# Minus the maximum of a cross-attention pair: put into the score banks by a broadcast transfer and ScalarE copies instead of ones products

## Chip, cores and metric

The kernel runs on one core of a Trainium2 chip. The metric is the device time of one execution in microseconds (us), lower is better; three executions of the kernel before were timed. All inputs and outputs are fp32.

## What is computed

One transformer block over 8 batch elements of 256 tokens with 128 features: self-attention, cross-attention over a context of 1601 rows of 96 features, and a gated feed-forward layer, each after a layer norm and with a residual sum. There are 16 heads of 64.

```python
def _attention(x, cond, wq, wk, wv, wo, bo):
    q = (x @ wq).reshape(B, Sq, N_HEADS, D_HEAD)
    k = (cond @ wk).reshape(B, Sk, N_HEADS, D_HEAD)
    v = (cond @ wv).reshape(B, Sk, N_HEADS, D_HEAD)
    attn = jnp.einsum('bqhd,bkhd->bhqk', q, k) * D_HEAD ** (-0.5)
    attn = jax.nn.softmax(attn, axis=-1)
    out = jnp.einsum('bhqk,bkhd->bqhd', attn, v).reshape(B, Sq, N_HEADS * D_HEAD)
    return out @ wo + bo
h = _layernorm(x, g1, b1);  x = _attention(h, h, wq1, wk1, wv1, wo1, bo1) + x
h = _layernorm(x, g2, b2);  x = _attention(h, cond, wq2, wk2, wv2, wo2, bo2) + x
h = _layernorm(x, g3, b3)
a, gate = jnp.split(h @ w_ff1 + b_ff1, 2, axis=-1)
return a * jax.nn.gelu(gate, approximate=False) @ w_ff2 + b_ff2 + x
```

## The kernel before

Everything stays in the core's own memory (SBUF) once loaded. Two heads are worked on together as a pair: 2 heads x 256 queries = 512 columns (`W`), one bank of the accumulator memory (PSUM). There are 8 pairs a batch element and so 64 cross pairs, numbered `g` = 0 to 63. The context is cut into 13 tiles of 128 keys (`CT`), and the cross stage is a loop over pairs and, in each, over tiles `t` = 0 to 12. Each engine has its own program written out in this order; they meet at semaphores. In step `t` of a pair:

- TensorE computes the scores of the tile three ahead (`LEAD_PE`), then side work (`plan`), then the values of tile `t` (`values`, lines 1630 to 1633). In step 10 it therefore starts on tile 0 of the next pair.
- ScalarE takes the exponentials of the tile two ahead (`LEAD_ACT`; lines 868 and 869, the same bank twice: in fp32 and rounded), then side work. At step 8 that is tile 10, at step 10 tile 12.
- VectorE takes the rest `p_lo` of the tile one ahead (line 1164), then the maxima of the pair after next (line 1145).

Products are made from high and low parts in a rounded fp32 format (`fp32r`), hence the names with `_hi` and `_lo`.

Scores lie in three banks (`s_ps`, `NSB` = 3), tile by tile in turn. Tiles 0 to 2 of a pair are computed whole. From tile 3 on a bank is not cleared: the stationary operand (`x_stat`, in the tensors `a_both` and `x_new`) then holds the difference between the keys of tile `t` and of tile `t - 3`, and the products add it to what the bank still holds. Minus the maximum of a query is therefore needed once per bank and pair. The kernel before puts it there by line 1599: a product of `ones0` (one row of ones, partition 96) with the row of 512 maxima, which stands in partition 96 of `ct_hi`. It begins the accumulation of tiles 0, 1 and 2, and four products of 256 columns (line 1604) follow.

The part of the stationary operand that differs from pair to pair (32 of its rows) is made anew for each next pair: a product into a free bank in four parts (line 1358, `kap_fill`, steps 5 to 8), a copy by ScalarE into `kap`, which lies in `wt` (line 784), and eight transfers of 32 rows from there into `a_both` and `x_new` (line 536, `kap_rows`; four after the second copy, four after the fourth).

All these transfers are issued by SyncE, in program order: for each pair the row of maxima of the next one (line 528, four transfers of 0.5 KB, from `negm`), at a batch's end the differences of the next context (line 546, `d_rows`), the first four of `kap_rows`, a small transfer of two rows for the last tile (line 573, after its exponentials), and the last four of `kap_rows`. SyncE waits in this order too.

Of the kernel before, what the change touches and what calls it, by code (L numbers as in the profile page):

```python
# [34 lines left out]
F32 = mybir.dt.float32  # L35
# [5 lines left out]
P = 128  # L41
# [3 lines left out]
NSB = 3  # L45
# [32 lines left out]
class Stage:  # L78


    def __init__(self, name, nt, krows, last_rows, drows, qrows, ahead, nq, mx_groups, ring):
        self.name = name
        self.nt = nt
        self.krows = krows
        self.lrows = [P] * (nt - 1) + [last_rows]
        self.drows = drows
        self.qrows = qrows
        self.ahead = ahead
        self.nq = nq
        self.mx_groups = mx_groups  # L90
        self.ring = ring

    def bank(self, hp, t):
        return self.ring[(hp * self.nt + t) % len(self.ring)]

    def slot(self, hp, t):

        return (hp * self.nt + t) % NPS

    def back(self, hp, t):  # L100

        n, i = len(self.ring), hp * self.nt + t
        return next(k for k in range(1, n + 1) if self.ring[(i - k) % n] == self.ring[i % n])

# [17 lines left out]
def build(nc, x, ctx, w, out):  # L122
# [10 lines left out]

    SELF = Stage("self", QT, [P] * QT, P, P, P, 4, 4, 2, [0, 1, 2, 0, 1, 2, 0, 1])
    CROSS = Stage("cross", CT, [P] * CT, sh.CLAST, DC + 1, DC, 2, 4, 16,
                  [t % NSB for t in range(CT)] + [(t + 1) % NSB for t in range(CT)])
    STAGES = (SELF, CROSS)

    with ExitStack() as stack:
# [64 lines left out]
        def flat(t):  # L204
# [8 lines left out]
        dk_lo = flat(w1[:])  # L213

        CT_A = 11
        ct32 = wt.rearrange("p a c d -> p (a c d)")[0:DC, SKP:SKP + CT_A * P]
# [33 lines left out]
                             "kap_ready", "kap_done", "qr_ready", "qr_done"))  # L250
        c32_done, c32_diff = sem("c32_done"), sem("c32_diff")
        kap_in = [sem(f"kap_in{n}") for n in range(2)]
        d_in = [sem(f"d_in{n}") for n in range(4)]
# [256 lines left out]
        def mrows(sp, st):  # L510
# [19 lines left out]
            def kap_rows(pr, n, parts=range(4)):  # L530
# [4 lines left out]
                for i in parts:  # L535
                    sp.dma_start(x_stat[i][DC:P, KAP_IN[n]].bitcast(F32),
                                 kap[QROWS * i:QROWS * i + QROWS, KAP_IN[n]].bitcast(F32)).then_inc(kap_in[n], 16)

            def d_rows(b, n, parts=(x_old, x_new)):

                sp.wait_ge(dhi_done, 4 * b + n + 1)
                if b > 0:
                    sp.wait_ge(s["scores_ready"], (b * NP_ - 1) * CT + DGROUPS[n][-1] + 1)
                src = dk_hi[0:DC, dcols(n)].bitcast(F32).rearrange("p (o c) -> p o c", o=1).to_broadcast([DC, 2, dwidth(n)])
                for dst in parts:
                    sp.dma_start(dst[0:DC, :, dcols(n)].bitcast(F32), src).then_inc(d_in[n], 16)

            def body(pr, last):
# [7 lines left out]
                if st is CROSS:  # L556
# [10 lines left out]
                    if after and pr.g == 0:  # L567
                        row(after)
                    if new:
                        d_rows(pr.b + 1, 2)  # L570
# [211 lines left out]
        def _(act):  # L782
# [20 lines left out]
            def d_high(n, b, bank):  # L803
# [4 lines left out]
                copy(dk_hi[0:DC, dcols(n)], bank[0:DC, 0:dwidth(n)]).then_inc(dhi_done, 1)  # L808

            def kap_copy(pr, n, bank):  # L810

                act.wait_ge(kap_ready, 4 * pr.g + n + 1)
                copy(kap[:, dcols(n)], bank[:, 0:dwidth(n)]).then_inc(kap_done, 1)
# [40 lines left out]
            def attention(st):  # L854
# [8 lines left out]
                def exponentials(pr, t):  # L863
                    r, bank, k, kr = pr.g * st.nt + t, st.bank(pr.hp, t), st.slot(pr.hp, t), st.krows[t]

# [6 lines left out]
                def body(pr, last):  # L872
                    steps, nxt = plan(st, pr, last)
                    for t in range(st.nt):
# [3 lines left out]
                        if ahead:  # L878
                            exponentials(*ahead)
                        for what, arg in steps[t]:  # L880
                            if what == "z":
# [81 lines left out]
        def _(dve):  # L963
            v = nc.vector

            def d_low(n, b, bank):

                dve.wait_ge(dhi_done, b * 4 + n + 1)
                v.tensor_tensor(out=dk_lo[0:DC, dcols(n)], in0=bank[0:DC, 0:dwidth(n)],
                                in1=dk_hi[0:DC, dcols(n)].bitcast(F32), op=ALU.subtract).then_inc(dlo_done, 1)  # L970

            def context_copy(n, b, bank):
# [184 lines left out]
            def attention(st):  # L1157
# [9 lines left out]
                def body(pr, last):  # L1167
                    steps, nxt = plan(st, pr, last)
                    for t in range(st.nt):
                        ahead = tile_ahead(st, pr, t, LEAD_DVE, last)  # L1170
                        if ahead:
                            low_part(*ahead)
# [139 lines left out]
        def _(pe):  # L1312
# [256 lines left out]
            def attention(st):  # L1569
                s = S[st.name]  # L1570

                def scores(pr, t):
                    kp, k = pr.bs % 2, pr.hp % st.nq
                    if t == 0:

                        pe.wait_ge(s["mrow_in"][k], (pr.g // st.nq + 1) * 64)
                        pe.wait_ge(s["qlo_done"], pr.g + 1)
                    d = st.back(pr.hp, t)
                    if d <= NSB:

                        pe.wait_ge(s["exp_done"], count(pr.g * st.nt + t - d + 1))
                    dst = s_ps[st.bank(pr.hp, t)]
                    c = slice(t * P, (t + 1) * P)
# [9 lines left out]
                    if pr.hp == 0:  # L1593
                        for n in range(4):
                            if t == DGROUPS[n][0]:
                                pe.wait_ge(d_in[n], 16 * D_DMAS * (pr.b + 1))
                    if t < NSB:

                        mm(dst[:], ones0[:], ct_hi[:, kp, m_row(pr)], start=True, stop=False)  # L1599

                    for part, q in enumerate((q_hi, q_lo)):
                        for hh in range(PAIR):
                            h = slice(hh * SQ, hh * SQ + SQ)
                            ins = mm(dst[:, h], x_stat[2 * hh + part][:, c], q[:, k, h], start=False, stop=(part, hh) == (1, 1),  # L1604
                                     skip_group_check=t >= NSB)
                    ins.then_inc(s["scores_ready"], 1)
# [215 lines left out]
```

## Time and profile before

| | us |
|---|---|
| median of 3 executions | 1795.58 (1794.25 to 1796.77) |
| the profiled execution | 1792.19 |
| its span in the profile | 1790.1 |
| TensorE busy | 1767.0 (99%) |
| VectorE busy | 1453.7 (81%) |
| ScalarE busy | 1447.5 (81%) |
| GpSimd busy | 440.9 (25%) |

The span is what the profiler saw of one execution; the execution's own time has a little around it. PE is TensorE, PEld its loading of stationary operands, ACT ScalarE, DVE VectorE, POOL GpSimd, SP SyncE; SPq is SyncE's queue of instructions, where it issues transfers. A product's recorded duration holds its way through the array, so products that follow each other overlap in the records; what one costs is the distance between starts. The same holds for ScalarE.

### The profile page before, as it was taken

What the parts mean: (1) busy time and instruction counts of PE and PEld (TensorE: products, weight loads), DVE (VectorE), ACT (ScalarE), POOL (GpSimd) and SP (SyncE); (2) the same over time, 40 slices, a digit from 0 to 9 for tenths busy, and PEclk for the clock granted to TensorE, in tenths of its full rate; (3) what the DMA queues carried; (4) which work ended last, traced back from release to release, by engine and by line L of the source; (5) the groups of instructions that cost most, each with busy time, mean ns of one, the idle gap of its engine ahead of it and who ended that gap; (6) DMA issues with size and microseconds to landing.
All of it is one profiled execution on the core that took longest, in us unless ns stands there. A gap on an engine that the chain in (4) does not pass through costs nothing.

```text
span 1790.1 us, 32233 instructions
## 1 busy us (share of the span) xinstructions
PE 1767.0 (99%) x10733; PEld 1530.8 (86%) x10733; DVE 1453.7 (81%) x2907; ACT 1447.5 (81%) x3164; POOL 440.9 (25%) x487
## 2 busy tenths in 40 slices
PE   7999999999999999999999999999999999999999
PEld 6888888878888888888888888888888888888887
DVE  5777777778888888888888888888888788888874
ACT  3688888867888888888888888888888888888883
POOL 0343333311231232024102421241223022301101
PEclk9999999999999999999999999999999999999999
DMA  5000010221114113311421141114112411131110
GB/s 131 1 2 2 9 33 2 39 53 40 39 41 111 40 39 83 79 39 41 101 59 39 40 112 39 40 39 119 43 40 45 115 39 39 40 98 39 39 39 25
DMA packets 136963, 90.17 MB, mean 50 GB/s; under 512 B 100128, under 2 KB 113312, under 8 KB 136800
## 3 DMA queue, kind: packets, MB, share of 16 engines
q1 hardware_dynamic: 134192, 87.77, 21.9%
q8 instruction: 88, 1.44, 0.3%
q10 hardware_dynamic: 2608, 0.34, 0.2%
q14 instruction: 75, 0.61, 0.1%
HBM read 11.08 MB, written 1.05 MB: 7 GB/s over the span
## 4 chain that ended last, share of the span: by engine, by line
PE 95%; DMA 1%; DVE 1%; SPq 1%; ACT 1%; issue 0%; ACTq 0%; DVEq 0%
PE bank L1604 21%; PE bank L1630 11%; PE bank L1633 11%; PE bank L1631 11%; PE bank L1565 11%; PE bank L1521 6%; PE bank L1599 3%; PE bank L1358 3%; PE bank L1561 2%; PE bank L1585 2%; PE bank L1542 2%; PE bank L1544 2%; PE bank L1543 2%; PE bank L1586 2%; PE bank L1587 2%; DMA x_new<-wt 1%
## 5 line engine op out<-in xcount | busy, mean ns | idle before, releaser
L1164 DVE TENSOR_TENSOR p_lo<-p,p_hi 128x512 fp32r<-128x512 f32 (+1 forms) x960 | 689.0, 718 | 8.1 <-ACT p_hi L869 7.3
L1145 DVE TENSOR_REDUCE mxp<-bank 128x1 f32<-128x400 f32 (+1 forms) x1024 | 560.4, 568 | 137.4 <-PE bank L1565 126.1
L868 ACT ACTIVATE p<-bank 128x512 f32<-128x512 f32 x960 | 588.0, 612 | 16.3 <-PE bank L1604 14.1
L869 ACT ACTIVATE p_hi<-bank 128x512 fp32r<-128x512 f32 x960 | 596.4, 621 | 0.0
L1565 PE MATMUL bank<-ct_hi,q_hi 96*128 96x400 f32 (+1 forms) x1024 | 319.5, 353 | 4.9 <-DVE mxp L1145 4.9
L733 POOL TENSOR_TENSOR o_sum<-o_sb,o_sum 128x256 f32<-128x256 f32 x112 | 89.3, 798 | 939.3 <-ACT o_sb L835 939.3
L1630 PE MATMUL bank<-p_hi,cn_hi 128*97 128x512 f32 x768 | 312.1, 406 | 0.4 <-ACT u_sb L784 0.4
L1633 PE MATMUL bank<-p_lo,cn_hi 128*97 128x512 f32 x768 | 302.8, 394 | 0.2 <-DVE p_lo L1164 0.2
L1631 PE MATMUL bank<-p_hi,cn_lo 128*97 128x512 f32 x768 | 301.8, 393 | 0.0
L1604 PE MATMUL bank<-q_lo,a_both 128*128 128x256 f32 x832 | 234.0, 281 | 0.0
L1604 PE MATMUL bank<-q_hi,x_new 128*128 128x256 f32 x832 | 233.9, 281 | 0.0
L1604 PE MATMUL bank<-q_hi,a_both 128*128 128x256 f32 x832 | 233.5, 281 | 0.0
L1604 PE MATMUL bank<-q_lo,x_new 128*128 128x256 f32 x832 | 233.4, 281 | 0.0
L1604 PEld LDWEIGHTS bank<-q_hi,a_both 128*128 128x128 f32 x832 | 156.8, 188 | 51.4
L1604 PEld LDWEIGHTS bank<-q_hi,x_new 128*128 128x128 f32 x832 | 157.0, 189 | 36.7
L1565 PEld LDWEIGHTS bank<-ct_hi,q_hi 96*128 96x128 f32 x1024 | 176.6, 189 | 10.4 <-DVE mxp L1145 8.5
L784 ACT ACTIVATE wt<-bank 128x512 fp32r<-128x512 f32 (+3 forms) x259 | 134.7, 520 | 55.5 <-PE bank L1358 46.6
L1633 PEld LDWEIGHTS bank<-p_lo,cn_hi 128*97 128x97 f32 x768 | 124.5, 162 | 53.7 <-DVE p_lo L1164 0.9
L835 ACT ACTIVATE o_sb<-bank,rden 128x128 f32<-128x128 f32 x512 | 145.8, 372 | 25.3 <-DVE rden L1086 20.0
L1129 DVE TENSOR_TENSOR q_lo<-bank,q_hi 128x512 fp32r<-128x512 f32 (+1 forms) x128 | 88.2, 689 | 84.7 <-ACT q_hi L784 84.6
L1604 PEld LDWEIGHTS bank<-q_lo,x_new 128*128 128x128 f32 x832 | 156.4, 188 | 0.0
L1604 PEld LDWEIGHTS bank<-q_lo,a_both 128*128 128x128 f32 x832 | 156.4, 188 | 0.0
(151 smaller groups left out, 2827.7 us busy)
## 6 DMA issues: line engine op xcount, KB each, us to landing
x_new<-wt SPq DMA_DIRECT2D x128, 112.0 KB, 2.3
a_both<-wt SPq DMA_DIRECT2D x128, 112.0 KB, 2.3
x_new<-wt SPq DMA_DIRECT2D x128, 96.0 KB, 2.2
a_both<-wt SPq DMA_DIRECT2D x128, 96.0 KB, 2.2
x_new<-raw SPq DMA_DIRECT2D x16, 384.0 KB, 5.0
a_both<-raw SPq DMA_DIRECT2D x16, 384.0 KB, 4.5
craw<-in_ctx SPq DMA_DIRECT2D x8, 576.0 KB
q_hi<-negm SPq DMA_DIRECT2D x256, 0.5 KB, 2.0
```

The source lines that it names most:

```text
L784: return nc.scalar.activation(dst, src, ACT.Copy)
L835: i = nc.scalar.activation(o_sb[:, hh, j, :], bank[:, j * (D + 2):j * (D + 2) + D], ACT.Copy, scale=rden[:, QT * hh + j:QT * hh + j + 1])
L868: nc.scalar.activation(p_32[0:kr, k, :], s_ps[bank][0:kr, :], ACT.Exp, scale=SCALE)
L869: nc.scalar.activation(p_hi[0:kr, k, :], s_ps[bank][0:kr, :], ACT.Exp, scale=SCALE).then_inc(s["exp_done"], 1)
L1145: v.tensor_reduce(mxp[:, k, n // 4, n % 4:n % 4 + 1], mx[n % len(mx)][:, 0:MXW[n % 4]], AX.X, ALU.max).then_inc(s["mx_read"], 1)
L1164: v.tensor_tensor(out=p_lo[0:kr, k, :], in0=p_32[0:kr, k, :], in1=p_hi[0:kr, k, :].bitcast(F32), op=ALU.subtract).then_inc(s["plo_done"], 1)
L1521: ins = mm(bank[:, j * (D + 2):(j + 1) * (D + 2)], u_sb[0:st.drows, hp % 2, c:c + P], bm[0:st.drows, h, :], start=True, stop=True)
L1565: ins = mm(mx[n % len(mx)][:, 0:xw], q_hi[0:DC, k, c:c + P], ct_hi[0:DC, kp, x0:x0 + xw], start=True, stop=True)
L1604: ins = mm(dst[:, h], x_stat[2 * hh + part][:, c], q[:, k, h], start=False, stop=(part, hh) == (1, 1), skip_group_check=t >= NSB)
L1630: mm(dst, vh, p_hi[0:kr, k, :], start=t == 0, stop=False)
L1631: mm(dst, vl, p_hi[0:kr, k, :], start=False, stop=False)
L1633: mm(dst, vh, p_lo[0:kr, k, :], start=False, stop=t == st.nt - 1).then_inc(s["pv_done"], 1)
```

## The change

For the first two cross pairs (`PLAIN` = 2) nothing changes in how the maxima come in. For the other 62:

- after the first four `kap_rows` transfers for the next pair, SyncE issues one transfer (`spread_row`) that copies the row of 512 maxima from its one partition into all 128 partitions of a buffer `mb` (256 KB written; two buffers by turns, in the tensors `zn_hi` and `zn_lo`, which the self-attention stage used);
- ScalarE copies that buffer into each of the three score banks (`seed_scores`), for the next pair's tiles 0, 1 and 2, each right behind the exponentials that used the bank last, in its steps 8, 9 and 10;
- TensorE leaves out line 1599 and waits for the copy (`seeded`) instead.

The order in which tiles take the three banks is now simply by turns over all pairs of a stage; before it was a ring written out. A VectorE version of the copy is in the code and not used, as `SEED_BY` has "act" three times.

```diff
+        mb = [t.rearrange("p a q c -> p (a q c)").bitcast(F32) for t in (zn_hi, zn_lo)]
+        PLAIN = 2
+        SEED_BY = ('act', 'act', 'act')
...
+            def spread_row(pr):
+
+                sp.wait_ge(s["mrow_in"][pr.hp % st.nq], (pr.g // st.nq + 1) * 64)
+                src = ct_hi[AUG:AUG + 1, pr.bs % 2, m_row(pr)].bitcast(F32).rearrange("p (o c) -> p o c", o=1).to_broadcast([1, P, W])
+                sp.dma_start(mb[pr.g % 2], src).then_inc(mb_in[pr.g % 2], 16)
...
                         kap_rows(after, 0)
                     if after and pr.g == 0:
                         row(after)
+                    if after and after.g >= PLAIN:
+                        spread_row(after)
                     if new:
                         d_rows(pr.b + 1, 2)
...
+            def seed_scores(pr, t):
+
+                act.wait_ge(mb_in[pr.g % 2], 16 * (pr.g // 2))
+                act.wait_ge(S["cross"]["exp_done"], pr.g * CT + t - NSB + 1)
+                copy(s_ps[CROSS.bank(pr.g, t)][:], mb[pr.g % 2]).then_inc(seeded[t], 1)
...
                         if ahead:
                             exponentials(*ahead)
+                        after = pr.next(1, last)
+                        if st is CROSS and after and after.g >= PLAIN:
+                            n = t + LEAD_ACT + NSB - CT
+                            if n >= 0 and n < NSB and SEED_BY[n] == "act":
+                                seed_scores(after, n)
...
-                    d = st.back(pr.hp, t)
-                    if d <= NSB:
-
-                        pe.wait_ge(s["exp_done"], count(pr.g * st.nt + t - d + 1))
-                    dst = s_ps[st.bank(pr.hp, t)]
+                    pe.wait_ge(s["exp_done"], count(pr.g * st.nt + t - NSB + 1))
+                    dst = s_ps[st.bank(pr.g, t)]
...
-                    if t < NSB:
-
+                    if t < NSB and pr.g < PLAIN:
                         mm(dst[:], ones0[:], ct_hi[:, kp, m_row(pr)], start=True, stop=False)
+                    if t < NSB and pr.g >= PLAIN:
+
+                        pe.wait_ge(seeded[t], pr.g - PLAIN + 1)
```

SyncE's queue in an ordinary cross pair before, from the first four `kap_rows` to the next such group; `wt` is where `kap` lies.

```order
L536 DMA a_both<-wt 32x896 [waits cross_scores_ready,kap_done]
L536 DMA a_both<-wt 32x896
L536 DMA x_new<-wt 32x896 x2
L573 DMA p_lo<-p_hi 2x512 [waits cross_exp_done]
L536 DMA a_both<-wt 32x768 [waits cross_scores_ready,kap_done]
```

The same place in the changed program; `zn_lo` is one of the two buffers `mb`, `ct_hi` holds the row.

```order
L536 DMA a_both<-wt 32x896 [waits cross_scores_ready,kap_done]
L536 DMA a_both<-wt 32x896
L536 DMA x_new<-wt 32x896 x2
L543 DMA zn_lo<-ct_hi 128x1x512 [waits cross_mrow_in1]
L581 DMA p_lo<-p_hi 2x512 [waits cross_exp_done]
L536 DMA a_both<-wt 32x768 [waits cross_scores_ready,kap_done]
```

The broadcast transfer now stands behind the four transfers that wait for ScalarE's second copy, and ahead of the small one for the last tile (line 573 before, 581 now).

ScalarE's program before, from the exponentials of tile 10 in step 8 to the side work of step 10; `bank` on the right is a score bank for `p` and `p_hi`.

```order
L868 ACTIVATE p<-bank 128x512 [waits cross_pv_done,cross_scores_ready]
L869 ACTIVATE p_hi<-bank 128x512
L784 ACTIVATE wt<-bank 128x256 [waits kap_ready]
L868 ACTIVATE p<-bank 128x512 [waits cross_pv_done,cross_scores_ready]
L869 ACTIVATE p_hi<-bank 128x512
L868 ACTIVATE p<-bank 128x512 [waits cross_pv_done,cross_scores_ready]
L869 ACTIVATE p_hi<-bank 128x512
L784 ACTIVATE q_lo<-bank 32x256 [waits qr_ready]
```

The same place now; the copies read `zn_lo` and write a score bank (line 784 before is line 792 now).

```order
L882 ACTIVATE p<-bank 128x512 [waits cross_pv_done,cross_scores_ready]
L883 ACTIVATE p_hi<-bank 128x512
L792 ACTIVATE bank<-zn_lo 128x512 [waits cross_exp_done,mb_in1]
L792 ACTIVATE wt<-bank 128x256 [waits kap_ready]
L882 ACTIVATE p<-bank 128x512 [waits cross_pv_done,cross_scores_ready]
L883 ACTIVATE p_hi<-bank 128x512
L792 ACTIVATE bank<-zn_lo 128x512 [waits cross_exp_done,mb_in1]
L882 ACTIVATE p<-bank 128x512 [waits cross_pv_done,cross_scores_ready]
L883 ACTIVATE p_hi<-bank 128x512
L792 ACTIVATE bank<-zn_lo 128x512 [waits cross_exp_done,mb_in1]
L792 ACTIVATE q_lo<-bank 32x256 [waits qr_ready]
```

Three copies have come in, the first ahead of the fourth `wt` copy and of the exponentials of tiles 11 and 12, and each waits for the broadcast transfer (`mb_in1`).

TensorE's program before, at the values of tile 9 and the next pair's tile 0 behind them.

```order
L1633 MATMUL bank<-p_lo,cn_hi 97x512 [waits cross_plo_done]
L1599 MATMUL bank<-ct_hi,ones 128x512 [waits qr_done,cross_exp_done,kap_in0,cross_qlo_done,cross_mrow_in3]
L1604 MATMUL bank<-q_hi,a_both 128x256
L1604 MATMUL bank<-q_hi,x_new 128x256
L1604 MATMUL bank<-q_lo,a_both 128x256
L1604 MATMUL bank<-q_lo,x_new 128x256
```

The same place now.

```order
L1662 MATMUL bank<-p_lo,cn_hi 97x512 [waits cross_plo_done]
L1633 MATMUL bank<-q_hi,a_both 128x256 [waits qr_done,kap_in0,cross_exp_done,seeded0,cross_qlo_done,cross_mrow_in3]
L1633 MATMUL bank<-q_hi,x_new 128x256
L1633 MATMUL bank<-q_lo,a_both 128x256
L1633 MATMUL bank<-q_lo,x_new 128x256
L1595 MATMUL bank<-ct_hi,q_hi 128x402 [waits cross_mx_read]
```

The product of 512 columns is gone, and the first product of 256 columns waits for the copy (`seeded0`).

## Rows read from the trace of the kernel before

**Rows 1.** Page of the whole kernel, engine shares and granted clock.

```profile
PE 1767.0 (99%) x10733; PEld 1530.8 (86%) x10733; DVE 1453.7 (81%) x2907; ACT 1447.5 (81%) x3164; POOL 440.9 (25%) x487
...
PEclk9999999999999999999999999999999999999999
```

**Rows 2.** Page, the chain that ended last, by engine.

```profile
PE 95%; DMA 1%; DVE 1%; SPq 1%; ACT 1%; issue 0%; ACTq 0%; DVEq 0%
```

**Rows 3.** Groups of instructions: busy us, mean ns, idle before.

```profile
L868 ACT ACTIVATE p<-bank 128x512 f32<-128x512 f32 x960 | 588.0, 612 | 16.3 <-PE bank L1604 14.1 <-PE bank L1587 0.3
...
L1599 PE MATMUL bank<-ct_hi,ones 97*128 97x512 f32 x192 | 77.6, 404 | 3.0 <-DMA x_new<-wt 2.7
...
L1585 PEld LDWEIGHTS bank<-q_hi,zt_hi 128*128 128x128 f32 x128 | 24.2, 189 | 4.5 <-DMA q_hi<-negm 1.5 <-ACT p_hi L869 0.2
```

**Rows 4.** Timeline of TensorE in one ordinary cross pair: start us, us.

```profile
904.29 0.33 PE L1358 MATMUL bank<-w,wk_r 96*128 96x384 f32 x1
...
906.00 0.40 PE L1358 MATMUL bank<-w,wk_r 96*128 96x512 f32 x1
...
911.54 0.40 PE L1599 MATMUL bank<-ct_hi,ones 97*128 97x512 f32 x1
911.78 0.28 PE L1604 MATMUL bank<-q_hi,a_both 128*128 128x256 f32 x1
...
916.16 0.39 PE L1624 MATMUL bank<-p_lo,cn_end 67*97 67x512 f32 x1
...
925.53 0.34 PE L1358 MATMUL bank<-w,wk_r 96*128 96x384 f32 x1
```

**Rows 5.** Timeline of SyncE's queue: the same pair, then a batch's last pair.

```profile
907.06 1.21 SPq L536 DMA_DIRECT2D a_both<-wt  x2
908.32 1.23 SPq L536 DMA_DIRECT2D x_new<-wt  x2
911.87 0.62 SPq L573 DMA_DIRECT2D p_lo<-p_hi  x1
...
1056.98 1.24 SPq L536 DMA_DIRECT2D x_new<-wt  x2
...
1061.97 0.73 SPq L573 DMA_DIRECT2D p_lo<-p_hi  x1
```

**Rows 6.** Timeline of ScalarE in the same pair.

```profile
908.52 0.59 ACT L868 ACTIVATE p<-bank 128x512 f32<-128x512 f32 x1
908.99 0.61 ACT L869 ACTIVATE p_hi<-bank 128x512 fp32r<-128x512 f32 x1
909.50 0.38 ACT L784 ACTIVATE wt<-bank 128x256 fp32r<-128x256 f32 x1
...
911.21 0.63 ACT L869 ACTIVATE p_hi<-bank 128x512 fp32r<-128x512 f32 x1
```

**Rows 7.** Waits of SyncE's queue: us in total, times, longest.

```profile
SPq L536 <- ACT wt L784: 321.6, 62, 6.1
```

**Rows 8.** Page, transfers: KB each, median us from issue to landing.

```profile
x_new<-wt SPq DMA_DIRECT2D x128, 112.0 KB, 2.3
...
q_hi<-negm SPq DMA_DIRECT2D x256, 0.5 KB, 2.0
```

**Rows 9.** Stretches: engines busy, granted clock, DMA share, GB/s.

```profile
1054.00:1056.00 2.00, 2.00 (x14) 1.75 (x13) 1.72 (x3) 1.88 (x4) 0.03 (x1) 1.00 1.03 295
...
908.50:910.50 2.00, 2.00 (x15) 1.79 (x14) 1.58 (x3) 2.00 (x6) 0.00 (x0) 1.00 0.78 181
```

**Rows 10.** Transfers between 20 and 26 us: GB/s in 40 slices.

```profile
GB/s 437 437 410 410 410 355 382 410 300 300 218 273 29 56 0 55 30 2 0 0 1 3 0 0 0 3 0 0 0 3 1 0 0 2 2 0 0 110 3 0
```

**Rows 11.** Timeline of TensorE: its first products, and alike ones near the end.

```profile
6.71 5.75 PE L1397 MATMUL bank<-mt,raw 128*128 128x128 f32 x32 [6.71 <-DVE mt L1032]
...
1782.92 3.74 PE L1786 MATMUL bank<-w,raw 128*128 128x128 f32 x32
```

**Rows 12.** The last stretch, granted clock after the busy times.

```profile
1785.00:1790.00 5.00, 1.66 (x15) 1.46 (x14) 0.69 (x1) 0.00 (x0) 0.00 (x0) 0.91 0.31 91
```

More of the change, by code:

```diff
@@ L78, with __init__ @@
 class Stage:
-    def __init__(self, name, nt, krows, last_rows, drows, qrows, ahead, nq, mx_groups, ring):
+    def __init__(self, name, nt, krows, last_rows, drows, qrows, ahead, nq, mx_groups):
         self.name = name
@@ L90, in __init__, with bank @@
         self.mx_groups = mx_groups
-        self.ring = ring
-    def bank(self, hp, t):
-        return self.ring[(hp * self.nt + t) % len(self.ring)]
+    def bank(self, g, t):
+        return (g * self.nt + t) % NSB
     def slot(self, hp, t):
         return (hp * self.nt + t) % NPS
-    def back(self, hp, t):
-        n, i = len(self.ring), hp * self.nt + t
-        return next(k for k in range(1, n + 1) if self.ring[(i - k) % n] == self.ring[i % n])
 class Pair:
@@ L132, in build @@
     assert MX0[-1] + MXW[-1] == sh.SK + sh.SK % 2
-    SELF = Stage("self", QT, [P] * QT, P, P, P, 4, 4, 2, [0, 1, 2, 0, 1, 2, 0, 1])
-    CROSS = Stage("cross", CT, [P] * CT, sh.CLAST, DC + 1, DC, 2, 4, 16,
-                  [t % NSB for t in range(CT)] + [(t + 1) % NSB for t in range(CT)])
+    SELF = Stage("self", QT, [P] * QT, P, P, P, 4, 4, 2)
+    CROSS = Stage("cross", CT, [P] * CT, sh.CLAST, DC + 1, DC, 2, 4, 16)
     STAGES = (SELF, CROSS)
@@ L213, in build @@
         dk_lo = flat(w1[:])
+        mb = [t.rearrange("p a q c -> p (a q c)").bitcast(F32) for t in (zn_hi, zn_lo)]
+        PLAIN = 2
+        SEED_BY = ('act', 'act', 'act')
+        SEED_STEP = {0: 9, 1: 10, 2: 11}
         CT_A = 11
@@ L251, in build @@
         c32_done, c32_diff = sem("c32_done"), sem("c32_diff")
+        seeded = [sem(f"seeded{t}") for t in range(NSB)]
+        mb_in = [sem(f"mb_in{k}") for k in range(2)]
         kap_in = [sem(f"kap_in{n}") for n in range(2)]
@@ L863, in exponentials @@
                 def exponentials(pr, t):
-                    r, bank, k, kr = pr.g * st.nt + t, st.bank(pr.hp, t), st.slot(pr.hp, t), st.krows[t]
+                    r, bank, k, kr = pr.g * st.nt + t, st.bank(pr.g, t), st.slot(pr.hp, t), st.krows[t]
                     act.wait_ge(s["scores_ready"], r + 1)
@@ L970, in d_low, with seed_scores @@
                                 in1=dk_hi[0:DC, dcols(n)].bitcast(F32), op=ALU.subtract).then_inc(dlo_done, 1)
+            def seed_scores(pr, t):
+                dve.wait_ge(mb_in[pr.g % 2], 16 * (pr.g // 2))
+                dve.wait_ge(S["cross"]["exp_done"], pr.g * CT + t - NSB + 1)
+                v.tensor_copy(s_ps[CROSS.bank(pr.g, t)][:], mb[pr.g % 2]).then_inc(seeded[t], 1)
             def context_copy(n, b, bank):
@@ L1170, in body @@
                         ahead = tile_ahead(st, pr, t, LEAD_DVE, last)
+                        after = pr.next(1, last)
+                        if st is CROSS and after and after.g >= PLAIN:
+                            for n in range(NSB):
+                                if t == SEED_STEP[n] and SEED_BY[n] == "dve":
+                                    seed_scores(after, n)
                         if ahead:
@@ L1604, in scores @@
                             ins = mm(dst[:, h], x_stat[2 * hh + part][:, c], q[:, k, h], start=False, stop=(part, hh) == (1, 1),
-                                     skip_group_check=t >= NSB)
+                                     skip_group_check=t >= NSB or pr.g >= PLAIN)
                     ins.then_inc(s["scores_ready"], 1)
```

## The prediction

> **What bounds the kernel now.** I read the page first: TensorE is busy 99% of the span at full granted clock [rows 1], and the chain that ended last is 95% TensorE [rows 2]. Nothing else is near; so a product removed is worth its time, and any wait put in front of TensorE costs its full length, since there is no slack to swallow it. Next the timeline of one ordinary cross pair. In TensorE's [rows 4] the products of side work give a clock for the pair: the first one of line 1358 starts at 904.29, that of the next pair at 925.53, so a pair takes 21.2 us. The second one starts at 906.00 and the ones product of the next pair at 911.54, 5.54 us later. SyncE's queue [rows 5] shows what happens between: it starts its first four transfers of the pair at 907.06 and is done issuing them at 909.55 (908.32 + 1.23), as each takes 0.6 us to issue. It was idle before that: it waits for ScalarE's second copy 62 times, 321.6 us in all [rows 7]. So this place in the queue is tied to TensorE's own progress (product, copy, issue) and cannot run ahead. ScalarE [rows 6] ends issuing the exponentials of tile 10 at about 909.5, when its next instruction starts.
>
> **What goes away.** The ones product costs the distance from its start to the next: 911.78 - 911.54 = 0.24 us [rows 4] (its recorded 404 ns [rows 3] holds the way through the array). Three in each of 62 pairs: 186 x 0.235 = 43.5 us, about 0.70 us a pair. The gain cannot be larger.
>
> **What comes in, on ScalarE.** A 128x512 pass costs 0.48 us when the next follows at once (908.52 to 908.99 [rows 6]), and is complete after 0.6 us [rows 3]. Three copies a pair are 1.44 us, 89 us in all. ScalarE is busy 81% [rows 1], so on the whole it can take them; the question is when the first can start.
>
> **What comes in, on SyncE and the transfer engines.** The new transfer is issued behind the four of line 536: not before 909.55 on the clock of rows 5. ScalarE reaches the first copy at 909.5 [rows 6] and waits there. It has no buffer to work from until the transfer has landed, and behind it in ScalarE's order stand the fourth `wt` copy, the exponentials of tiles 11 and 12 and the other two copies. TensorE wants tile 0 at 911.54. A transfer takes 2.0 us to land even with 0.5 KB [rows 8], so with the copy (0.6 us and 0.1 for the semaphore) tile 0 starts at 909.6 + landing + 0.7 at the earliest. In short, TensorE's start on tile 0 moves by (landing - 1.25) us.
>
> **How long the landing takes** is what decides, and the trace has no large transfer from a single partition. The bounds. From below: 256 KB are 16 KB for each of 16 engines; in 908.5 to 910.5, while rows of `wt` were moved, the engines were busy 78% at 181 GB/s [rows 9], 14.5 GB/s each, so 16 KB take 1.1 us and the landing 3.1. (The very least would be the 2.0 of the 0.5 KB transfers.) From above: if the one source partition serves one engine at a time at this same speed, 256 KB take 18.1 us and the landing 20.1. Between them I go by how speed falls with the partitions that are read: loads into all 128 partitions reach 437 GB/s, 27.3 for each engine [rows 10]; the differences, read from 96 partitions, 295 GB/s at 1.03 busy, 17.9 an engine; the `wt` rows, read from 32, 14.5 an engine, 232 together [rows 9]. The engines stay busy and get slower as fewer partitions take part, so the memory's side limits them, not the engines. For a single partition I take what one engine has at its best, 27.3 GB/s: 262,144 bytes take 9.6 us, the landing 11.6.
>
> The Trainium skill, page "SBUF — State Buffer", section "Door 1: The DMA port swizzle", says that the partitions hang in groups of eight on 16 ports of 27.2 GB/s for transfers, and that a transfer gets only the ports its partitions reach. It speaks against this change, and the drop from 128 to 32 source partitions in the trace agrees with it. By that rule the landing is estimated at 2.0 + 9.6 us and the time comes to about 2505; by the lower bound from the rows, in which the source does not matter, to 1907.
>
> **The clock.** TensorE then stands still for about 10 us in each pair. Rows show what standing still does: TensorE's last product ends at 1786.66 (1782.92 + 3.74 [rows 11]), and the granted clock of 1785 to 1790 is 0.91 [rows 12], so behind that it fell to the lower of its two levels. And the first 32 products of the kernel take 5.75 us where 32 of nearly the same size take 3.74 near the end [rows 11]: a start from rest costs 2.0 us. I add 2.0 us a pair. If the clock did not fall, this is nothing; if it stays low for twice as long, 4.
>
> The Trainium skill, page "TensorE: Matmul & The Clock Gate", section "Part 1: The HAM clock gate", has an idle TensorE at 1.2 GHz until it has been busy again. With this rule the 2.0 us stand; without it the forecast would be about 2385.
>
> **What else moves.** The last tile's small transfer (line 573) is issued after the exponentials of tile 12. ScalarE gets there 0.3 + 0.96 + 0.48 + 0.96 us after its first copy starts, in all 2.8 us with the end; with 0.6 to issue and 2.0 to land that is 5.0 after the landing, 4.3 after tile 0 starts. TensorE wants it 4.62 us after the ones product (916.16 - 911.54 [rows 4]), 3.9 without the three products: 0.3 us late at full clock; with 2.0 us lost to the clock it comes in time. The new order of the banks costs nothing: the waits it moves are for exponentials, and of those the self stage's show 0.2 us in all [rows 3]. The 62 issues on SyncE (0.6 us each) lie in its idle time. `d_rows` at a batch's end are issued earlier than the new transfer, so nothing of theirs is late; there the issue has more time, as the first four end at 1058.22 and line 573 comes at 1061.97, 3.75 us later against 2.32 [rows 5]: 1.4 us less for each of 7 pairs, 10 us.
>
> **The sum.** Per pair: landing 11.6 - 1.25 = +10.35; products -0.70; clock +2.0; together +11.65. 62 x 11.65 = 722, less 10: +712. The profiled execution took 1792.2; 1792.2 + 712 = 2504. It was 3.4 us below the median of the runs, which is within what runs differ by; I say 2505.
>
> **Rivals.**
>
> 1. *The transfer spreads at packet speed* (landing 3.1 us). For it: sixteen engines have eight rows each, and rows of this size move at such a speed elsewhere. Against: the fall with fewer source partitions. Tile 0 moves by 3.1 - 1.25 = 1.85; less 0.70; no clock loss in so short a gap; plus 0.3 for the small transfer and some 0.4 for ScalarE's backlog (between none and the 1.44 us of its copies). 1.85 a pair, 62 x 1.85 = 115: 1907, from 1865 to 1975.
> 2. *The source partition serves one engine at a time, at 14.5 GB/s* (landing 20.1). 18.85 - 0.70 + 2.0 = 20.15 a pair: 1249 - 10, about 3035.
> 3. *The landing is as short as the smallest seen*, 2.0 us: 0.75 - 0.70, between nothing and the backlog's 0.7 a pair: 1795 to 1840.
> 4. *Faster: the wait is hidden.* If tile 0 moves by less than the 0.70 us that TensorE saves, the kernel gains; that point is a landing of 1.95 us, in a place with no backlog. Were the buffer always full when ScalarE comes, the whole 43.5 us would show: about 1750. For it only: ScalarE's 19% of idle time. Against: the transfer stands behind four that wait for ScalarE's copy in the same pair, and even 0.5 KB take 2.0 us.
>
> **How the numbers follow.** The forecast (landing near 11.6) has 0.52; its own range is 2345 (clock never falls, landing 11) to 2650 (clock low for twice as long). Rival 1 has 0.22; something between it and the forecast, a landing of 4 to 10 us, 0.08; rival 2 has 0.10; rival 3 has 0.05, of which 0.02 is no change; rival 4 has 0.03. A range for 8 in 10 must take in rival 1 and all between: 1860 to 2660, which leaves out rivals 2 to 4 and a tail. Within 0.2% (3.6 us) counts as no change, about what three runs can tell. Faster 0.03, same 0.02, slower 0.95.
>
> **What would show it.** In the changed profile: ScalarE's first copy of `zn_hi` or `zn_lo` in a pair waits some 11 us for the transfer, the other two do not; the page gives the new transfer 256 KB and 11 to 12 us to landing; TensorE's wait for the first product of tile 0 grows from nothing to some 10 us a pair in 62 pairs and its share of the span to about 75%; the granted clock shows fives among its nines in the cross stage; a pair takes 33 us. If the landing reads 3 us, the step on the source partition is wrong and rival 1 holds. If it reads 11 to 12 and the clock stays full, the clock's step is wrong and the time is near 2385. I would be wrong altogether if the transfer were issued earlier than the order says.

## The result and the profile after

The changed kernel takes 2507.12 us (median, 2505.82 to 2507.95) against 1796.05 in the same session: a ratio of 1.397, interval 1.395 to 1.399, 711 us slower. 2505 was forecast. Its profiled execution has a span of 2505.3 us.

The page of the changed kernel, first the lines that answer to [rows 1] and [rows 2], then its new transfers:

```profile
PE 1876.6 (75%) x10547; PEld 1602.4 (64%) x10547; DVE 1462.1 (58%) x2907; ACT 1558.7 (62%) x3350; POOL 440.8 (18%) x487
...
PEclk9999998788888888888888888888888888887879
...
PE 56%; DMA 28%; ACT 7%; SPq 6%; issue 2%; DVE 1%; ACTq 0%; DVEq 0%
...
zn_hi<-ct_hi SPq DMA_DIRECT2D x31, 256.0 KB, 11.2
zn_lo<-ct_hi SPq DMA_DIRECT2D x31, 256.0 KB, 11.2
```

TensorE was busy 99% and 95% of the chain; now it is busy 75%, and 28% of the chain is transfers, nearly all of it the new one: 62 of them, 11.2 us each from issue to landing. The granted clock is below full in every slice of the cross stage. The waits of the changed kernel (in total, times, longest) name the same place:

```profile
PE bank L1633 <- ACT bank L792: 608.3, 62, 10.9
ACT bank L792 <- DMA zn_lo<-ct_hi: 350.5, 31, 12.0
ACT bank L792 <- DMA zn_hi<-ct_hi: 344.9, 31, 12.2
```

ScalarE's first copy of a pair waits 11.2 us in the mean, TensorE's tile 0 behind it 9.8. One pair of the changed kernel in the three timelines, beside [rows 4 to 6]. SyncE's queue, two issues in pairs that follow each other:

```profile
1206.61 0.59 SPq L543 DMA_DIRECT2D zn_hi<-ct_hi  x1
...
1239.03 0.59 SPq L543 DMA_DIRECT2D zn_lo<-ct_hi  x1
```

ScalarE, from the exponentials of tile 10 to those of tile 0 of the next pair:

```profile
1206.04 0.60 ACT L883 ACTIVATE p_hi<-bank 128x512 fp32r<-128x512 f32 x1
1217.80 0.60 ACT L792 ACTIVATE bank<-zn_hi 128x512 f32<-128x512 f32 x1 [11.17 <-DMA zn_hi<-ct_hi]
1218.34 0.37 ACT L792 ACTIVATE wt<-bank 128x256 fp32r<-128x256 f32 x1
...
1219.77 0.60 ACT L792 ACTIVATE bank<-zn_hi 128x512 f32<-128x512 f32 x1
...
1221.47 0.60 ACT L792 ACTIVATE bank<-zn_hi 128x512 f32<-128x512 f32 x1
```

TensorE, the last product ahead of the wait, the first behind it, products of the same kind one tile later, and the last tile's (line 1653, 1624 before):

```profile
1208.36 0.40 PE L1662 MATMUL bank<-p_lo,cn_hi 128*97 128x512 f32 x1
1218.55 0.55 PE L1633 MATMUL bank<-q_hi,a_both 128*128 128x256 f32 x1 [9.80 <-ACT bank L792]
...
1219.12 0.41 PE L1633 MATMUL bank<-q_lo,a_both 128*128 128x256 f32 x1
1219.33 0.41 PE L1633 MATMUL bank<-q_lo,x_new 128*128 128x256 f32 x1
...
1221.77 0.28 PE L1633 MATMUL bank<-q_lo,a_both 128*128 128x256 f32 x1
1221.89 0.28 PE L1633 MATMUL bank<-q_lo,x_new 128*128 128x256 f32 x1
...
1223.96 0.39 PE L1653 MATMUL bank<-p_lo,cn_end 67*97 67x512 f32 x1
```

The pair takes 32.4 us (1206.61 to 1239.03). Products of 256 columns start 0.21 us apart behind the wait and 0.12 one tile later. From the first product of tile 0 to that of line 1653 it is 5.41 us (1218.55 to 1223.96); before it was 4.38 (911.78 to 916.16 [rows 4]), or 3.91 without the two ones products in it. So 1.5 us are lost here in this pair, and 2.3 us in the mean over the 62 pairs of the trace. The stretches of that pair (busy time of PE, PEld, DVE, ACT, POOL, then the granted clock, DMA share, GB/s) show why:

```profile
1204.00:1206.50 2.50, 2.50 (x17) 2.24 (x16) 1.96 (x5) 2.49 (x6) 0.00 (x0) 1.00 0.39 92
...
1212.00:1214.00 2.00, 0.00 (x0) 0.00 (x0) 0.00 (x0) 0.00 (x0) 0.00 (x0) 0.50 0.95 29
1217.80:1220.00 2.20, 1.45 (x6) 1.37 (x7) 0.29 (x1) 2.10 (x5) 0.00 (x0) 0.50 0.00 0
1220.00:1222.00 2.00, 2.00 (x9) 1.61 (x8) 1.48 (x3) 1.91 (x4) 0.00 (x0) 0.57 0.00 0
1222.00:1224.00 2.00, 2.00 (x14) 1.68 (x12) 0.68 (x3) 1.94 (x6) 0.00 (x0) 1.00 0.29 71
```

From 1212 to 1214 no engine works at all and the clock is at its lower level (0.50, that is 1.2 of 2.4 GHz). The transfer engines are 95% busy in that stretch and move 29 GB/s together. So it is not one engine doing it alone: all are at work, and all are slow. What holds them is tested below.

### The profile page after: what moved, and what is told of

The parts are those of the page before. It is cut to its first block, busy times and chain, and to the rows that moved or that the text cites. A ratio compares the mean times of both kernels' runs of the same rounds, so it can differ in the third digit from the quotient of the medians.

```text
span 2505.3 us, 32474 instructions
## 1 busy us (share of the span) xinstructions
PE 1876.6 (75%) x10547; PEld 1602.4 (64%) x10547; DVE 1462.1 (58%) x2907; ACT 1558.7 (62%) x3350; POOL 440.8 (18%) x487
## 3 DMA queue, kind: packets, MB, share of 16 engines
q8 instruction: 88, 1.44, 0.2%
## 4 chain that ended last, share of the span: by engine, by line
PE 56%; DMA 28%; ACT 7%; SPq 6%; issue 2%; DVE 1%; ACTq 0%; DVEq 0%
DMA zn_hi<-ct_hi 14%; DMA zn_lo<-ct_hi 14%; PE bank L1633 13%; PE bank L1659 6%; SPq L536 6%; PE bank L1660 6%; PE bank L1595 6%; PE bank L1662 6%; PE bank L1551 5%; ACT wt L792 2%; ACT p L882 1%; ACT p_hi L883 1%; ACT bank L792 1%; PE bank L1612 1%; PE bank L1591 1%
## 5 line engine op out<-in xcount | busy, mean ns | idle before, releaser
L1633 PE MATMUL bank<-q_hi,a_both 128*128 128x256 f32 x832 | 260.8, 314 | 608.3 <-ACT bank L792 608.3
L1633 PEld LDWEIGHTS bank<-q_hi,a_both 128*128 128x128 f32 x832 | 175.7, 211 | 695.8 <-issue 635.0
L1595 PE MATMUL bank<-ct_hi,q_hi 96*128 96x400 f32 (+1 forms) x1024 | 340.3, 374 | 5.8 <-DVE mxp L1170 4.9
L1659 PE MATMUL bank<-p_hi,cn_hi 128*97 128x512 f32 x768 | 338.9, 441 | 0.5 <-ACT u_sb L792 0.4
L1660 PE MATMUL bank<-p_hi,cn_lo 128*97 128x512 f32 x768 | 325.3, 424 | 0.0
L1662 PE MATMUL bank<-p_lo,cn_hi 128*97 128x512 f32 x768 | 323.8, 422 | 0.2 <-DVE p_lo L1189 0.2
L792 ACT ACTIVATE bank<-zn_lo 128x512 f32<-128x512 f32 x93 | 55.9, 601 | 356.4 <-DMA zn_lo<-ct_hi 350.5
L792 ACT ACTIVATE bank<-zn_hi 128x512 f32<-128x512 f32 x93 | 55.9, 601 | 350.6 <-DMA zn_hi<-ct_hi 344.9
L1633 PEld LDWEIGHTS bank<-q_hi,x_new 128*128 128x128 f32 x832 | 177.1, 213 | 38.2
L1633 PEld LDWEIGHTS bank<-q_lo,a_both 128*128 128x128 f32 x832 | 175.9, 211 | 0.0
## 6 DMA issues: line engine op xcount, KB each, us to landing
zn_hi<-ct_hi SPq DMA_DIRECT2D x31, 256.0 KB, 11.2
zn_lo<-ct_hi SPq DMA_DIRECT2D x31, 256.0 KB, 11.2
```

The costliest lines, as they stand in the source:

```text
L792: return nc.scalar.activation(dst, src, ACT.Copy)
L1595: ins = mm(mx[n % len(mx)][:, 0:xw], q_hi[0:DC, k, c:c + P], ct_hi[0:DC, kp, x0:x0 + xw], start=True, stop=True)
L1659: mm(dst, vh, p_hi[0:kr, k, :], start=t == 0, stop=False)
L1660: mm(dst, vl, p_hi[0:kr, k, :], start=False, stop=False)
L1662: mm(dst, vh, p_lo[0:kr, k, :], start=False, stop=t == st.nt - 1).then_inc(s["pv_done"], 1)
```

## Experiments

In each, "the sum" is the forecast's without its term for the clock and without the 10 us for the batch ends: (landing - 1.25) - 0.70 us a pair. What is left over is called the rest.

### What makes the transfer slow: four other transfers in the same place

```diff
-                src = ct_hi[AUG:AUG + 1, ...].to_broadcast([1, P, W])
+                src = wo...[:, 0:W]                                # from 128 partitions
+                src = wo...[0:16, 0:W]....to_broadcast([16, 8, W])     # 16 neighbours
+                src = wo...[0:64:4, 0:W]....to_broadcast([16, 8, W])   # 16, four apart
```

> The changed kernel, but the per-pair transfer of 256 KB reads a weight tensor that lies in all 128 partitions instead of the row in one; the scores are not shifted by their maximum. Bytes, rows written, place in the queue and waits are the same. Theory (the single source partition is what is slow): landing 3.0 to 3.3 us, per pair 1.85 less 0.70 plus 0.4, no loss to the clock: 1885 to 1910 us. Rival (the size or the 128 rows of the transfer are what is slow): landing 11.2, about 2507 us.

> The changed kernel, but the transfer of 256 KB reads 16 neighbouring partitions (0 to 15) of a weight tensor, each for 8 rows written; the scores are not shifted by their maximum. If each partition is limited by itself: the same landing as from 16 partitions four apart. If groups of neighbouring partitions share one way out (four groups of four here): 2.4 us of moving, landing about 4.0 us, and 1.2 us longer than with 16 partitions four apart; time about 1792 + 62 x (4.0 - 1.25 - 0.70 + 0.4) = 1945.

> As the run with 16 neighbouring partitions, but they are 0, 4, 8 to 60, four apart. If each partition is limited by itself: the same landing as there. If groups of neighbouring partitions share one way out: eight ways instead of four, 1.2 us of moving, landing about 3.0 us, time about 1792 + 62 x (3.0 - 1.25 - 0.70 + 0.4) = 1882, some 60 us below the run with neighbours.

The fourth halves the bytes:

```diff
-                src = ....to_broadcast([1, P, W])
-                sp.dma_start(mb[pr.g % 2], src)
+                src = ....to_broadcast([1, P // 2, W])
+                sp.dma_start(mb[pr.g % 2][0:P // 2], src)
```

> The changed kernel, but the transfer fills only partitions 0 to 63 of the buffer (128 KB, still from the one partition); the other half of the keys keeps whatever the buffer held. Theory (bytes over one partition's rate): landing 1.6 + 4.8 = 6.4 us; 62 x 4.8 = 298 us less than the changed kernel, 2210 us, and if the granted clock then stays full another 90, so 2120. Rival (a fixed latency of a broadcast): landing 11.2 and 2507.

The landings, one line from the list of transfers of each run: 128 partitions, 16 neighbours, 16 four apart, and half the rows from one.

```profile
zn_lo<-wo SPq DMA_DIRECT2D x31, 256.0 KB, 2.4
```

```profile
zn_lo<-wo SPq DMA_DIRECT2D x31, 256.0 KB, 4.3
```

```profile
zn_lo<-wo SPq DMA_DIRECT2D x31, 256.0 KB, 3.1
```

```profile
zn_lo<-ct_hi SPq DMA_DIRECT2D x31, 128.0 KB, 6.4
```

| source | KB | landing us | median us | ratio (95%) | clock | per pair | rest |
|---|---|---|---|---|---|---|---|
| 128 partitions | 256 | 2.4 | 1948.19 | 1.086 (1.084, 1.087) | 0.996 | 2.47 | 2.02 |
| 16, four apart | 256 | 3.1 | 1990.81 | 1.109 (1.107, 1.110) | 0.974 | 3.16 | 2.01 |
| 16 neighbours | 256 | 4.3 | 2074.84 | 1.156 (1.154, 1.158) | 0.950 | 4.51 | 2.16 |
| one | 128 | 6.4 | 2204.52 | 1.229 (1.227, 1.230) | 0.915 | 6.61 | 2.16 |
| one (the changed kernel) | 256 | 11.2 | 2507.12 | 1.397 (1.395, 1.399) | 0.859 | 11.47 | 2.22 |

Clock is the mean granted clock of the profiled execution. Per pair is the difference to the kernel before of the same session, divided by 62. The rival, that size or the 128 rows written are slow, falls: the same bytes from 128 partitions land in 2.4 us. From one partition 128 KB less are 4.8 us less, which is 27.3 GB/s, and what is left at no bytes is 1.6 us. Sixteen neighbours are 1.2 us slower than sixteen four apart, so it is not each partition by itself that is limited but groups of neighbours with one way out: the 1.2 us expected. How large such a group is, these runs do not show. The Trainium skill, page "SBUF — State Buffer", section "Door 1: The DMA port swizzle", states such a rule and gives one way, which it calls a port, 27.2 GB/s. The 27.3 GB/s measured from one partition agree with it.

The times did not come as expected, though. The four landings were foretold within 0.6 us (2.4 for 3.0 to 3.3, 3.1 for 3.0, 4.3 for 4.0, 6.4 for 6.4), but three of the times are 38 to 130 us longer than expected: 1948 for 1885 to 1910, 1991 for 1882, 2075 for 1945. The rest is 2.0 to 2.2 us a pair, whatever the landing and whatever the clock, where I had put 0.4.

### The clock: TensorE kept busy in the wait

```diff
+                    if t == 0 and pr.g >= PLAIN and pr.hp != PREP + 1:
+                        pe.wait_ge(s["out_read"], pr.g - 1)
+                        for _ in range(40):
+                            mm(o_ps[:], ones0[:], ct_hi[:, kp, m_row(pr)], start=True, stop=True)
                     if t < NSB and pr.g >= PLAIN:
                         pe.wait_ge(seeded[t], pr.g - PLAIN + 1)
```

> The changed kernel with 40 ones products of 512 columns (9.4 us) into a bank that is free there, ahead of TensorE's wait for the first copy, in 54 of the 62 pairs: TensorE is busy while the transfer is under way. Theory (1.5 to 2.0 us a pair are lost to the lower clock behind the wait): the clock stays full in those pairs and the time falls by 80 to 108 us, to 2400 to 2427. Rival (behind the wait ScalarE sets the pace and the clock costs nothing): 2505 to 2510.

2486.82 us, ratio 1.385 (1.383, 1.387): 20 us less than the changed kernel, 0.38 a pair in 54 pairs, not 80 to 108. The clock did stay up; its mean over the kernel is 0.983 against 0.859, and the other 8 pairs still have the idle wait. TensorE's waits moved instead. Of the kept-busy kernel, the weight load at the head of a tile (PEld), whose idle time (last column) now has other releasers:

```profile
L1637 PEld LDWEIGHTS bank<-q_hi,a_both 128*128 128x128 f32 x832 | 157.9, 190 | 274.5 <-issue 111.3 <-ACT p_hi L883 65.4 <-ACT bank L792 55.2
```

Of the changed kernel, the same:

```profile
L1633 PEld LDWEIGHTS bank<-q_hi,a_both 128*128 128x128 f32 x832 | 175.7, 211 | 695.8 <-issue 635.0 <-ACT p_hi L883 0.4
```

Waits for exponentials (`p_hi`) were 0.4 us and are 65.4: as soon as TensorE is quick behind the wait, it meets ScalarE, which is late. The time lies between theory and rival, and much nearer the rival's 2505 to 2510.

### ScalarE relieved: one copy in place of three, the same late transfer

```diff
-                    if t < NSB and pr.g < PLAIN:
+                    if t < NSB and (pr.g < PLAIN or t > 0):
                         mm(dst[:], ones0[:], ct_hi[:, kp, m_row(pr)], start=True, stop=False)
-                    if t < NSB and pr.g >= PLAIN:
+                    if t < 1 and pr.g >= PLAIN:
...
-                            if n >= 0 and n < NSB and SEED_BY[n] == "act":
+                            if n == 0 and SEED_BY[n] == "act":
```

> The changed kernel with the same late transfer, but ScalarE copies only into the bank of tile 0; tiles 1 and 2 have their ones products again. Nothing is left out. Theory (after the long wait ScalarE sets the pace, as it stood still with its exponentials behind the copy): two copies of 0.75 us less, two products of 0.235 us more a pair, 62 x 1.0 = 64 us below the changed kernel, about 2443. Rival (behind the wait TensorE at its lower clock sets the pace): two products more at half the clock, 62 x 0.9 = 58 us above it at most, about 2536 to 2565.

2534.78 us, ratio 1.412 (1.410, 1.414): 27.7 us above the changed kernel. At full clock two products more a pair are 62 x 0.47 = 29 us. In this trace they cost more, as they stand where the clock is still low: from the start of such a product to the next it is 0.41 us for tile 1 and 0.27 for tile 2 in the mean of the 62 pairs, 0.68 together and 42 us in all. So two copies fewer gave back about 15 us, 0.23 a pair, where 93 were expected; my theory of this run was wrong, and the rival's lower end (2536) was nearly met. Clock 0.858 as before. With the sum (0.235 for the one product left out) the rest is 2.21, of which 0.21 is what the two products cost above full clock.

The two runs together: the higher clock with ScalarE late leaves a rest of (2486.8 - 1794.9) / 62 - 9.95 + 0.70 = 1.91; a relieved ScalarE with the low clock leaves 2.0 to 2.2; both at once 2.22. Two limits lie beside each other behind the wait, nearly equal, and the longer counts; they do not add up. In the changed kernel the longer is the clock: its loads wait 0.4 us in all for exponentials, and the 2.3 us that it loses from tile 0 to the last tile are about the whole rest. A run with both removed was not made.

### No transfer to wait for

```diff
-                    if after and after.g >= PLAIN:
+                    if after and after.g in (PLAIN, PLAIN + 1):
                         spread_row(after)
...
-                act.wait_ge(mb_in[pr.g % 2], 16 * (pr.g // 2))
+                act.wait_ge(mb_in[pr.g % 2], 16)
```

> The changed kernel, but the two buffers are filled once, for the third and fourth cross pair, and all later pairs copy these old maxima into their banks: the per-pair transfer is left out, the ScalarE copies and the missing ones products stay. Theory (the whole loss is the wait for the transfer): about 1750 us, that is 43.5 us below the kernel before, and TensorE's wait for the copies near nothing. Rival (ScalarE's 186 copies, 89 us of its time, reach the chain too): 1770 to 1850, with waits of TensorE for ScalarE in the cross stage.

1823.8 us, ratio 1.016 (1.015, 1.018). Waits of this run, TensorE's and its loads':

```profile
PE bank L1633 <- ACT bank L792: 20.6, 2, 10.3
...
PEld bank L1633 <- ACT p_hi L883: 20.3, 43, 0.6
PEld bank L1659 <- ACT u_sb L792: 13.3, 49, 0.9
PEld bank L1595 <- ACT q_hi L792: 13.0, 50, 0.3
```

The first row is the two pairs that still have a transfer: 20.6 us. Without it the kernel is still 8 us slower than before, not 43.5 faster. The other three rows add up to 46.6 us, most of the 52 us between 43.5 faster and 8 slower, and all three are waits for ScalarE (exponentials, the copy of the values, the queries). ScalarE, three instructions of this run:

```profile
936.81 0.60 ACT L883 ACTIVATE p_hi<-bank 128x512 fp32r<-128x512 f32 x1
937.50 0.60 ACT L792 ACTIVATE bank<-zn_lo 128x512 f32<-128x512 f32 x1
938.04 0.37 ACT L792 ACTIVATE wt<-bank 128x256 fp32r<-128x256 f32 x1
```

The copy starts 0.69 us after the exponentials instead of the usual 0.48, since it must wait until they have left the bank, and takes 0.54 until the next: 0.75 us of ScalarE's time for a copy, 2.25 a pair, not 1.44. So my rival 4 was priced wrong: even hidden, the change gives back what it gains.

### The transfer issued early

```diff
                     if after and pr.g > 0:
                         row(after)
+                    if after and after.g >= PLAIN:
+                        spread_row(after)
...
-                    if after and after.g >= PLAIN:
-                        spread_row(after)
```

> The changed kernel with the one-partition transfer issued right behind the row of maxima at the start of the pair, ahead of the four line 536 transfers. On the clock of the pair shown before it then lands at 922.1 + 11.2 = 933.3, where ScalarE wants it at 930.7 and TensorE at 932.8. Theory (only the landing's place matters, but the line 536 transfers now queue behind it on the same engines and land 1 to 3 us late): 1.5 to 3 us a pair, 1890 to 1980 us. Rival (transfers of different partitions pass each other and nothing queues): 1.2 us a pair, about 1865.

2056.35 us, ratio 1.147 (1.143, 1.150), 4.2 us a pair and 76 us above the range that I expected. In this run TensorE waits for the transfers behind it:

```profile
PE bank L1633 <- DMA x_new<-wt: 133.6, 33, 10.3
PE bank L1633 <- ACT p_hi L883: 76.5, 29, 3.9
```

The transfers of line 536 that follow the broadcast now land late, 4.2 (`x_new`) and 5.0 us (`a_both`) after their issue (medians of the page), where the changed kernel has 2.2. So the early issue moves part of the wait to `x_new` and the exponentials. These transfers write partitions 96 to 127, and the broadcast's source, partition 96, is among them; this run alone does not tell whether others would be held up too. The changed kernel tells it at a batch's end, where a transfer of the differences (`d_rows`), which reads and writes partitions 0 to 95, is issued right behind the broadcast. Between 1403.5 and 1405.5 of its trace, and at the same place (1058.2 to 1060) of the kernel before:

```profile
a_both<-raw SPq DMA_DIRECT2D x1, 384.0 KB, 12.8
```

```profile
a_both<-raw SPq DMA_DIRECT2D x1, 384.0 KB, 5.1
```

It lands 7.7 us later with the broadcast ahead of it. The broadcast's source is not among its partitions; those that the broadcast writes are, as it writes all 128, so what it queues for is not shown.

### Early and in two steps, with three copies, with two, and with two a step later

```diff
-                src = ....to_broadcast([1, P, W])
-                sp.dma_start(mb[pr.g % 2], src).then_inc(mb_in[pr.g % 2], 16)
+                src = ....to_broadcast([1, 32, W])
+                sp.dma_start(buf[0:h], src).then_inc(mb_first, 16)     # h = 32
+                sp.wait_ge(mb_first, 16 * (i + 1))
+                for n in range(1, 4):
+                    sp.dma_start(buf[h * n:h * n + h], buf[0:h]).then_inc(mb_in[i % 2], 16)
...
+                    if after and is_seeded(after):       # third pair on, not a batch's first
+                        spread_row(after)                # right behind row(after)
```

> A version meant to beat both: the transfer is issued at the start of the pair and in two steps, first the one partition into 32 partitions (64 KB, 2.4 us of moving), then these 32 into the other 96 by three transfers; a batch's first pair keeps its ones products, so 55 pairs have copies. Nothing is left out. Theory: landed by about 930 on the clock of the pair shown before, ScalarE wants it at 930.7; 55 x 0.70 = 38 us gained, about 1757 us. Rival (the wait of SyncE for the first step, or the copies on ScalarE, hold up others): 1780 to 1830.

```diff
-                            if n >= 0 and n < NSB and SEED_BY[n] == "act":
+                            if n >= 0 and n < 2 and SEED_BY[n] == "act":
```

> The version in two steps, but ScalarE copies only into the banks of tiles 0 and 1; tile 2 keeps its ones product. Nothing is left out. With three copies that version took 1804.8: 38.6 us of products gone and 48 us lost to ScalarE's pace. Theory (ScalarE had about 1 to 2 us a pair in which it waited around the turn of the pair, two copies of 0.75 us fit there and the third did not): 25.8 us gained, 5 to 15 lost, 1775 to 1785. Rival (every copy costs the same 0.29 us net of slack): 1795 - 26 + 32 = 1801.

```diff
-                            n = t + LEAD_ACT + NSB - CT
+                            n = t + LEAD_ACT + NSB - CT - 1
```

> As the run with two banks, but each of the two copies stands one step later in ScalarE's order, behind the exponentials of the next tile too, so that it need not wait for the end of the exponentials of its own bank (0.2 us each time). Theory: 0.4 us a pair less on ScalarE, 3 to 15 us below the run with two banks. Rival (the copy now ends after TensorE wants the bank): the same place as that run or up to 20 us above it.

| version | median us | ratio (95%) | TensorE, ScalarE in the chain |
|---|---|---|---|
| two steps, three copies | 1804.80 | 1.005 (1.003, 1.007) | 72%, 17% |
| two steps, two copies | 1779.97 | 0.992 (0.991, 0.993) | 88%, 1% |
| two copies, a step later | 1777.39 | 0.990 (0.989, 0.992) | 93%, 1% |

The chain lines from the pages of the three, in this order:

```profile
PE 72%; ACT 17%; issue 6%; DMA 3%; SPq 2%; DVE 1%; ACTq 0%; DVEq 0%
```

```profile
PE 88%; DMA 5%; SPq 3%; DVE 1%; ACT 1%; issue 1%; ACTq 0%; DVEq 0%
```

```profile
PE 93%; DMA 3%; SPq 2%; DVE 1%; ACT 1%; issue 1%; ACTq 0%; DVEq 0%
```

The first step lands in 3.9 us and the three of the second in 2.0 (medians of their pages), against 11.2 in one. With three copies ScalarE stands in the chain with 17% and the version loses 10 us: 38.6 us of products gone, 48 given back, 0.88 us a pair. With two, 25.8 us of products go and 15 arrive, and ScalarE is out of the chain: the third copy is the one that did not fit. What takes the other 11 us was not tested. Placing them a step later is 2.6 us better in the medians, with intervals that overlap, so that step is not settled. Both versions beat the kernel before, by 0.8% and 1.0%.

### The order of the banks alone

```diff
     def bank(self, hp, t):
-        return self.ring[(hp * self.nt + t) % len(self.ring)]
+        return (hp * self.nt + t) % NSB          # called with g for hp
...
-                    d = st.back(pr.hp, t)
-                    if d <= NSB:
...
+                    pe.wait_ge(s["exp_done"], count(pr.g * st.nt + t - NSB + 1))
```

> The kernel before with only the new order of the banks (by turns over all pairs of a stage, every tile waits for the exponentials three tiles back); ones products as before, no transfer, no copies. Theory: it costs and gains nothing, 1795 us within 3. Rival (the ring's two shorter distances made TensorE wait): 1785 to 1791.

1794.75 us against 1795.21, ratio 0.9999 (0.9991, 1.0008): nothing, as costed.

## Why the prediction was right, and where a term was not

The place, the length and the cause of the wait were right. That the total came within 2 us was in part luck: the landing was put 0.4 us a pair too long, and the rest 0.4 too short.

- **Where the wait would stand**: right. The first copy waits 11.2 us, behind four issues of line 536, and the place in SyncE's queue is tied to TensorE's progress; the other two copies of a pair do not wait for the transfer.
- **The landing**: 11.6 forecast, 11.2 measured. The bytes' part, 9.6 us at 27.3 GB/s, is met exactly (4.8 us for half of them); the fixed part is 1.6 us, not 2.0. The argument, that engines stay busy and slow down with fewer source partitions [rows 9, 10], is shown by the four other sources. What it could not tell is that neighbours share; that came from the run with 16 four apart.
- **Tile 0's delay**: 10.35 forecast; 11.2 - 1.25 = 9.95.
- **The products**: 0.70 a pair stands on [rows 4] (186 x 0.235 is 43.7 us, not 43.5); no run measures it by itself. The run with two products more has them at a lower clock and takes two copies out as well.
- **The clock**: 2.0 forecast and a rest of 2.22 measured. The mechanism was shown (0.50 behind the wait, and 2.3 us lost between tile 0 and the last tile), but it is not 2.0 us that the kernel could win back: with the clock kept up the time fell by 0.38 a pair only. The statement that without the clock's fall the time would be near 2385 was wrong; it was 2487.
- **ScalarE's backlog** is the term that was mis-sized. I took a copy at 0.48 us, and a backlog of 0.4 (within 0 to 1.44) where the clock did not cover it. Measured, a copy takes 0.75, and ScalarE alone is worth 1.9 to 2.0 us a pair in the two runs in which the clock hardly fell (0.983 and 0.996). In the sum this did not show, since the clock's 2.0 stood in its place. Against the forecast's 11.65 a pair less the batch ends' 10 us, which is 11.48, 11.47 was measured: the landing gave 0.40 less, and the rest, 2.22 against 2.0 less 0.16 for the batch ends, 0.38 more.
- **The rivals** are where it shows. Rival 1 had 1907 for a landing of 3.1 us; the run with just this landing took 1991. Rival 4 had 1750 for a hidden wait; the runs without a wait give 1803 (1823.8 less the 20.6 of its two transfers) and 1805. The speed-up that I gave 0.03 was not to be had with three copies by any transfer tried here.
- **The batch ends**: 1.4 us less forecast for each of 7 pairs. TensorE's wait there is 9.0 to 9.3 us in six of them, against 9.8 in an ordinary pair, and 10.3 in one, about 4 us less in all and not 10. The forecast also had all `d_rows` ahead of the new transfer; one group stands right behind it, and landed late (12.8 us), but no wait of TensorE for it shows.
- **The small transfer** (line 573): its terms, 2.8 + 0.6 + 2.0, add up to 5.4 and not 5.0, and they leave out the first copy. SyncE issued it 3.6 us after the landing (1221.40 against 1217.80), and TensorE waited 0.2 us for it in the whole kernel. That it comes in time since the clock is low was right.
- **The share of TensorE** (75%) and a pair of 33 us (32.4) came as written. The clock is below full in the cross stage, as written, but the page shows sevens and eights and no fives, since one of its 40 slices holds two pairs.

## What to carry to other kernels

A broadcast out of one partition is paid per byte written, at the rate of one group of neighbouring partitions; in two steps, first into 32 partitions and from there into the other 96, it took 3.9 + 2.0 us in place of 11.2. Other splits were not tried. Moving work from the bounding engine to one that is 81% busy must be priced at the place where it is put: what the receiver costs there includes the wait for its own last instruction, and what is queued behind it. Where two causes delay the same stretch, removing each by itself tells whether they add up: here neither gave back more than 0.4 us of a rest of 2.2.

## What was not expected of the hardware

A transfer that is slow at its source holds up what is issued behind it, also a transfer that does not touch the source partition: 384 KB of differences landed after 12.8 us instead of 5.1. With the early issue the 112 KB transfers behind it made TensorE wait 133.6 us in all, against 2.7 before [rows 3]. And a small one: ScalarE needs 0.69 us from the start of a 128x512 pass to the start of the next when that next must wait for its end, 0.48 when it need not.
